# Two of three attention score stages: float32 scores over head-wise widened Q for part of the queries

### Which function is being tuned?

```python
def _L1_attn_a_ref(x, Wq, Wk, Wv, Wo, bo):        # FULL
    ...
    left = x[..., :E // 2]
    q = (left @ Wq.T).reshape(N, S, H, Dh)        # Dh = 4
    k = (left @ Wk.T).reshape(N, S, H, Dh)
    ...
    energy = jnp.einsum('nqhd,nkhd->nqkh', q, k)
    att = jax.nn.softmax(energy / scale, axis=2)
    ...

def _L1_attn_b_ref(x, w_in, b_in, w_out, b_out):  # WINDOW
    ...
    qkv = x @ w_in.T + b_in                       # HD = 8
    ...
    scores = jnp.einsum('bhqd,bhkd->bhqk', q, k) / jnp.sqrt(jnp.asarray(HD, x.dtype))
    i = jnp.arange(s)[:, None]
    j = jnp.arange(s)[None, :]
    allowed = (j <= i) & (j >= i - W)             # W = 128
    scores = jnp.where(allowed[None, None], scores, jnp.asarray(-1000000000.0, x.dtype))
    attn = jax.nn.softmax(scores, axis=-1)
    ...

x = x + _L1_attn_a_ref(_layernorm(x), ...)        # FULL
x = x + _L1_ffn_ref(_layernorm(x), ...)
x = x + _L1_attn_b_ref(_layernorm(x), ...)        # WINDOW
x = x + _L1_ffn_ref(_layernorm(x), ...)
```

### What was edited?

For the first four units of FULL (query tile 0, first head group) and for query tiles 0 and 1 of WINDOW, scores are computed from float32 Q and K with no slots. `QZ` holds Q once per head, multiplied by a 0/1 column that keeps only the rows of that head (feature row r belongs to head r mod 16). So one float32 matmul with K of a key tile as weights gives all heads of a unit at once: 256 columns per key tile in FULL, 512 in WINDOW. `QZ` lies in the memory of `QP`, which the second attention has finished with. `head_q` fills it: four heads per instruction on VectorE for tile 0, one head per instruction on ScalarE for tile 1. ScalarE also copies a float32 K (all of it in FULL, part 0 in WINDOW). WINDOW has no slots for Q of part 0 and no mid and low of it; its second part's transpose and projections move from before the pipeline into its first units. The 40 warm transposes ahead of FULL's loop and the 40 ahead of WINDOW's are gone. Cut to its core:

```diff
@@ -40,7 +40,7 @@
 WARM_NORM, WARM_ROOT, WARM_TOTAL, WARM_DOWN = 25, 15, 20, 30
-WARM_AHEAD = (25, 40, 40)
+WARM_AHEAD = 25
 WARM_GAPS = {"outproj": 7, "turnraw": 8, "ffn_out": 10}
 WARM_INPUT, WARM_LAST = 7, 10
...
@@ -205,6 +208,23 @@
                 ("proj_v", a, p), *places("k", a, p), *qs, *places("q", a, p), *q_out]
     return [("proj_k", a, p), ks[0], ("proj_q", a, p), qs[0], ("mid", "k", a, p), ("mid", "q", a, p), *q_out, ks[1], qs[1], ("low", "k", a, p),
             ("low", "q", a, p), ks[2], qs[2], ("proj_v", a, p), *[e for g in range(2) for what in "kq" for e in places(what, a, p)[g::2]]]
+def own_rows(a, it, hg):
+    return a == WINDOW and part_of(it) == 0 or a == FULL and (it, hg) == (0, 0)
+def wide_by(it):
+    return "dve" if it == 0 else "act"
+def proj_wide_first(a):
+    ks = [("spread_k", a, 0, part) for part in range(3)]
+    return [("proj_k", a, 0), ("wide_q", a, 0), ("head_q", a, 0, 0), ks[0], ("mid", "k", a, 0), ks[1], ("low", "k", a, 0), ks[2],
+            ("head_q", a, 0, 1), ("proj_v", a, 0), *places("k", a, 0), ("head_q", a, 0, 2), ("head_q", a, 0, 3)]
 def ffn(x, p, made, each):
...
@@ -330,12 +350,10 @@
                 order.add(kind, a, 2 * units[k - late][1] + units[k - late][2], *sets)
     ahead = RING if units[0][0] in (POS, FULL) else 0
-    if units[0][0] in (POS, WINDOW):
-        order.add("warm", WARM_AHEAD[units[0][0]])
+    if units[0][0] == POS:
+        order.add("warm", WARM_AHEAD)
     for k in range(ahead):
         scores(k, 0)
-    if units[0][0] == FULL:
-        order.add("warm", WARM_AHEAD[FULL])
     for k in range(last + 1):
         scored, many = k < len(units), units[0][0] != "a"
         tight = scored and units[k][0] == POS and k >= 2
...
@@ -451,6 +469,7 @@
     mid = [out(POS, "xa", "xb", p) + ffn("xb", p, ("outproj", POS, "xb", p), 1 if p == NP - 1 else 2)
            + norm("xb", p, ("ffn_out", "xb", p)) + [("banks", ODD_BANKS)] * (p == NP - 1) + proj(FULL, p) for p in parts]
+    mid[1][1:1] = [("head_q", FULL, 0, g) for g in range(2)]
     per = len(units_of(POS)) // NT
     copies = [(0, 0, later + [("qh_load", 1)]), (2, 3, [("qh_mask", 1, 0), ("qh_mask", 1, 1), ("prep", 2)])]
     for it in range(2, NT):
...
@@ -463,12 +482,13 @@
     attention(order, FULL, [out(FULL, "xb", "xc", p) + losses("xc", p, ("outproj", FULL, "xc", p)) for p in parts])
     order.some(kept_warm(route("xc")))
     ups = [norm("xc", p, ("up", "xc", p)) for p in parts]
-    heads = [proj(WINDOW, p) for p in parts]
-    order.some([("up", "xc", 0), *ups[0][:3], ("up", "xc", 1), *ups[0][3:6], ("warm", WARM_LATE[0]), ups[0][6], *ups[1][:6]])
-    order.some(heads[0] + [("warm", WARM_LATE[1]), ups[1][6]] + heads[1])
-    attention(order, WINDOW, [out(WINDOW, "xc", "xout", p) + losses("xout", p, ("outproj", WINDOW, "xout", p)) for p in parts])
+    first, later = proj_wide_first(WINDOW), proj(WINDOW, 1)
+    order.some([("up", "xc", 0), *ups[0][:3], ("up", "xc", 1), *ups[0][3:6], ("warm", WARM_LATE[0]), ups[0][6], *ups[1][:3]])
+    order.some(first[:3] + ups[1][3:6] + first[3:8] + [first[9], ("warm", WARM_LATE[1])] + [first[8], *first[10:]])
+    attention(order, WINDOW, [out(WINDOW, "xc", "xout", p) + losses("xout", p, ("outproj", WINDOW, "xout", p)) for p in parts],
+              [(0, 2.5, [ups[1][6], *later]), (1, 4, [("head_q", WINDOW, 1, g) for g in range(4)])])
     order.some(kept_warm(route("xout")) + [(kind, *x, p) for p in parts for kind, x in (("up", ("xout",)), ("store", ()))])
     return order.events
...
@@ -538,12 +558,15 @@
         VO = [sb(f"VO{a}", [P, NT, H, VC]) for a in range(3)]
         QH = sb("QH", [P, 2, H, P])
+        QZ = QP[:, :, :].rearrange("p h t -> p (h t)").bitcast(F32).rearrange("p (t h i) -> p t h i", t=2, h=H)
         picks = QO[:, 0:H // 2, :].rearrange("p h t -> p (h t)").bitcast(F32).rearrange("p (h r) -> p h r", h=H)
         MX = sb("MX", [P, RING, BANK], BF16)
         NM = sb("NM", [P, RING, 4], BF16)
         OS = sb("OS", [P, 2, 2 * P])
         rec = sb("rec", [P, 2, HPG])
         AN = [sb(f"AN{a}", [P, NT, E]) for a in range(3)]
+        QW, KW = {FULL: AN[WINDOW][:, :, :].rearrange("p t e -> p (t e)"), WINDOW: Qrest}, QF
         ATT = sb("ATT", [E, T])
         arec = sb("arec", [P, NT])
...
@@ -916,7 +940,13 @@
                 it, hg, q, _ = args
                 nh, ni = shape(a)
                 per_bank = BANK // (nh * ni)
-                if q == 0:
+                if own_rows(a, it, hg):
+                    g = ev.last("head_q", a, it, (HPG * hg + nh * q) // 4)
+                    pe.wait_ge(widened[wide_by(it)], g.c["wide_" + wide_by(it)])
+                    if (it, hg, q) == (0, 0, 0):
+                        pe.wait_ge(split, ev.last("proj_k", a, half if a == FULL else 0).c["split"])
+                elif q == 0:
                     mine = {part_of(jt) for s, jt in keys(a, it).items() if s // per_bank == half}
                     for what, part in [("k", n) for n in sorted(mine)] + [("q", part_of(it))]:
...
@@ -936,7 +966,11 @@
                     if a != POS:
                         h0 = HPG * hg + nh * q
-                        for h in range(nh):
+                        if own_rows(a, it, hg):
+                            ins = pe.matmul(sc[:, s, :, :], KW[0:d_rows(a), P * jt:P * jt + P], QZ[0:d_rows(a), it, h0:h0 + nh, :],
+                                            start=not begun, stop=False, skip_group_check=True)
+                            begun = True
+                        for h in range(0 if own_rows(a, it, hg) else nh):
                             ins = pe.matmul(sc[:, s, h, :], at_tile(KO, jt)[:, h0 + h, :], at_tile(QO, it)[:, h0 + h, :],
                                             start=not begun, stop=False, skip_group_check=True)
                             begun = True
...
@@ -1267,10 +1304,24 @@
                 ins.then_inc(split, 1)
             def proj_q(ev, a, p):
-                high(ev, Q3, a, p, f"bq{a}", QF if a == POS else None)
+                high(ev, Q3, a, p, f"bq{a}", QF if a == POS else QW[FULL] if (a, p) == (FULL, 0) else None)
             def proj_k(ev, a, p):
-                high(ev, K3, a, p, f"bk{a}")
+                if a == FULL:
+                    act.wait_ge(q_stored[p], 16)
+                high(ev, K3, a, p, f"bk{a}", KW if a == FULL or (a, p) == (WINDOW, 0) else None)
+            def wide_q(ev, a, p):
+                copy_out(ev, QW[a][0:d_rows(a), cols(p)], M(ev)[0:d_rows(a), 0:width(p)], ACT.Identity, bias=w(f"bq{a}", d_rows(a)))
+            def head_q(ev, a, it, g):
+                if wide_by(it) != "act":
+                    return
+                for h in range(4 * g, 4 * g + 4):
+                    ins = act.activation(QZ[0:d_rows(a), it, h, :], QW[a][0:d_rows(a), P * it:P * it + P], ACT.Copy,
+                                         scale=w("headof", d_rows(a))[:, h:h + 1])
+                ins.then_inc(widened["act"], 1)
             def weigh(ev, a, g, sets):
                 copy_out(ev, OS[:, g % 2, P * sets[0]:P * sets[-1] + P], M(ev)[:, 0:P * len(sets)])
...
@@ -1485,6 +1536,18 @@
             def proj_k(ev, a, p):
                 rest(ev, Krest, K3, f"bk{a}", a, p)
+            def head_q(ev, a, it, g):
+                if wide_by(it) != "dve":
+                    return
+                rows, hs = d_rows(a), slice(4 * g, 4 * g + 4)
+                if a == FULL:
+                    dve.wait_ge(split, ev.last("proj_q", a, 0).c["split"])
+                else:
+                    dve.wait_ge(*read(ev.last("wide_q", a, 0)))
+                dve.tensor_tensor(QZ[0:rows, it, hs, :], QW[a][0:rows, P * it:P * it + P].unsqueeze(1).broadcast_to([rows, 4, P]),
+                                  w("headof", rows)[:, hs].unsqueeze(2).broadcast_to([rows, 4, P]), ALU.mult).then_inc(widened["dve"], 1)
             def mid(ev, what, a, p):
                 rows, all_, rest_ = d_rows(a), *((K3, Krest) if what == "k" else (Q3, Qrest))
                 dve.wait_ge(*read(ev.last(f"proj_{what}", a, p)))
```

More of the change, by code:

```diff
@@ L72 @@
     ("ident", P), ("wq_a", E), ("wk_a", E), ("wv_a", E), ("bq_a", 1), ("bk_a", 1), ("bv_a", E),
-    ("onehot", IB), ("relwin", RWC), ("relends", 2), ("relpart", 3),
+    ("onehot", IB), ("headof", H), ("relwin", RWC), ("relends", 2), ("relpart", 3),
     ("wq0", E), ("wk0", E), ("wv0", E), ("bq0", 1), ("bk0", 1), ("bv0", E), ("wo0", E), ("bo0", E),
@@ L87 @@
     PREP_COLS += _cols
-FILLS = {"qh_make", "turnx", "turnraw", "a_v", "a_q", "a_k", "a_out", "proj_q", "proj_k", "proj_v", "weigh", "renorm", "unturn", "outproj",
+FILLS = {"qh_make", "turnx", "turnraw", "a_v", "a_q", "a_k", "a_out", "proj_q", "proj_k", "wide_q", "proj_v", "weigh", "renorm", "unturn", "outproj",
          "hidden", "ffn_out", "enc", "dec", "total", "base", "down", "prep_uv", "prep_pr", "prep_u"}
@@ L159, in add @@
         c["dve"] = c.get("dve", 0) + steps
+        if kind == "head_q":
+            by = "wide_" + wide_by(args[1])
```

(11 more changed lines are left out.)

### What does the profiler show before the change?

One profiled execution on the slowest core, in us unless ns is written; L12 is line 12 of the kernel. 1 busy time (PEld: TensorE's weight loads), 2 busy tenths in 40 slices (PEclk: granted clock), 3 DMA queues, 4 the chain that ended last, 5 costly groups with the idle time before them and its releaser, 6 DMA issues.

```text
span 372.9 us, 9768 instructions; the slowest of 8 cores (366.5 to 372.9 us)
## 1 busy us (share of the span) xinstructions
PE 313.9 (84%) x4083; PEld 260.6 (70%) x4083; DVE 230.3 (62%) x622; ACT 156.7 (42%) x356; POOL 39.6 (11%) x62
## 2 busy tenths in 40 slices
PE   8968677999999989878759998897887659997884
PEld 3757567999999878757647676775775637775763
DVE  3575842655554455742558888894568639886555
ACT  6544300433443442453205666565541205544640
POOL 4210004198003000001010000000000110000000
PEclk9999988999999999999978999999998969999999
DMA  6630247440040000012030000000000483000000
GB/s 137 170 141 2 78 114 168 117 111 6 4 114 2 2 2 2 2 30 58 2 84 3 3 2 4 2 2 0 2 3 0 104 170 69 4 2 2 0 2 29
DMA packets 12731, 16.26 MB, mean 44 GB/s; under 512 B 1472, under 2 KB 10560, under 8 KB 12176
## 3 DMA queue, kind: packets, MB, share of 16 engines
q1 hardware_dynamic: 11824, 13.63, 14.8%
q0 software_dynamic: 832, 1.97, 2.5%
q10 hardware_dynamic: 32, 0.04, 0.1%
HBM read 11.24 MB, written 4.39 MB: 42 GB/s over the span
## 4 chain that ended last, share of the span: by engine, by line
PE 62%; DVE 15%; ACT 12%; issue 6%; DMA 3%; SPq 1%; POOL 0%; DVEq 0%; ACTq 0%; POOLq 0%
PE SB L969 10%; PE MB L1082 9%; PE SB L1002 8%; PE SB L940 7%; ACT PT L1206 4%; PE SB L952 4%; DVE MX L1407 3%; PE TB L992 2%; PE TB L853 2%; PE SB L944 2%; ACT sq L1306 2%; PE TB L858 2%; PE SB L866 2%; DVE NM L1415 1%; PE SB L1148 1%
## 5 line engine op out<-in xcount | busy, mean ns | idle before, releaser
L1206 ACT ACTIVATE PT<-SB 128x512 f32<-128x512 f32 x156 | 84.8, 594 | 102.9 <-PE SB L1002 102.8
L1407 DVE TENSOR_REDUCE MX<-SB 128x128 bf16<-128x512 f32 (+3 forms) x122 | 100.1, 825 | 22.0 <-PE SB L940 10.1
L1415 DVE TENSOR_REDUCE NM<-TB 128x2 bf16<-128x256 bf16 (+2 forms) x83 | 38.7, 467 | 35.6 <-PE TB L992 35.1
L1002 PE MATMUL SB<-negident_b,NM 128*128 128x256 bf16 (+1 forms) x372 | 49.7, 261 | 6.4 <-DVE NM L1415 6.3
L969 PE MATMUL SB<-QH,W 128*128 128x128 f32 x320 | 48.4, 288 | 0.0
L940 PE MATMUL SB<-QO,KO 128*128 128x128 bf16 x368 | 35.1, 230 | 14.1 <-DMA QO<-slots_q 6.4
L940 PEld LDWEIGHTS SB<-QO,KO 128*128 128x128 bf16 x368 | 23.1, 101 | 27.1 <-issue 14.2
L969 PEld LDWEIGHTS SB<-QH,W 128*128 128x128 f32 x320 | 41.0, 194 | 0.0
L1002 PEld LDWEIGHTS SB<-negident_b,NM 128*128 128x128 bf16 x372 | 31.3, 99 | 13.3 <-DVE NM L1415 9.3
L1082 PE MATMUL MB<-PT,VO 128*16 128x128 f32 x1088 | 36.5, 274 | 1.8 <-DVE Krest L1479 0.8
L853 PE MATMUL TB<-ident_b 128*128 128x128 bf16 x479 | 32.3, 223 | 1.5 <-ACT rs L1221 1.5
(11 more groups left out here) (226 smaller groups left out, 411.9 us busy)
## 6 DMA issues: line engine op xcount, KB each, us to landing
QH<-q_scratch SPq DMA_DIRECT2D x3, 1024.0 KB, 8.0
W<-packed_dram SPq DMA_DIRECT2D x1, 1874.0 KB, 12.5
W<-packed_dram SPq DMA_DIRECT2D x1, 932.0 KB, 6.9
slots_k<-K SPq DMA_DIRECT2D x4, 192.0 KB, 3.1
slots_q<-Q SPq DMA_DIRECT2D x4, 192.0 KB, 3.2
PT<-packed_dram SPq DMA_DIRECT2D x1, 640.0 KB, 7.7
slots_k<-K SPq DMA_DIRECT2D x4, 128.0 KB, 2.7
slots_q<-Q SPq DMA_DIRECT2D x4, 128.0 KB, 3.6
```

The source lines that it names most:

```text
L1002: ins = pe.matmul(dst, NM[:, r, i:i + 1].broadcast_to([P, P]), negident_b[:, :].unsqueeze(1).broadcast_to([P, reps, P]), start=False, stop ...
L1206: act.activation(probs(a, 2 * it + hg)[:, t, h0:h0 + nh, i0:i0 + ni], slots(a, r)[:, t, :, :], ACT.Exp, scale=8.0 ** -0.5).then_inc(draine ...
L1407: ins = dve.tensor_reduce(dst, src, AX.X, ALU.max)
L1415: dve.tensor_reduce(NM[:, r, 0:q], TB[:, 0:P * q].rearrange("p (q j) -> p q j", q=q), AX.X, ALU.max).then_inc(rowmax_ready, 1)
```

### How fast was the old version?

| what | value |
|---|---|
| time, median of 3 runs | 377.11 us (375.24 to 378.4) |
| the profiled execution's own time | 374.69 us |
| span of its slowest core in the trace | 372.9 us |
| TensorE busy | 313.9 us (84%) |
| VectorE busy | 230.3 us (62%) |
| ScalarE busy | 156.7 us (42%) |
| TensorE idle just before L940 (scores), in sum | 14.1 us |

### What happened to the run time?

The kernel now needs 1.6% more time.

The changed kernel is slower: 383.03 us (median of 4 runs, 380.44 to 383.39) against 376.48 us of the kernel before in the same session; the ratio is 1.0158 with a 95% interval of 1.0107 to 1.0209. The profiled execution took 382.99 us, with spans of 375.0 to 381.2 us by core, against 366.5 to 372.9.

The account below looks back on a forecast made before the run. The prediction took waits for slot DMAs to hold up the starts of FULL and WINDOW, their removal being paid in TensorE time. Gains of 2.1 and 1.7 us sum to 3.8, giving 373.4 us, range 369.5 to 378.

Parts of the forecast that it names:

- the price of FULL's new score matmuls: FULL's start: 0.43 us per 256-column float32 matmul, 1.7 us per unit instead of about 0.45, three units some 5 us.
- Removing the wait: FULL's start: without the slot wait the fourth unit comes about 3.3 us earlier, gives back 1.2, so 2.1 us net.
- The way to slower: WINDOW: clock falls while VectorE fills QZ, half-speed float32 scores add up to 6 us, 380 in all; slower by over 1%: 0.11.
- the lead: WINDOW's start: without the slot wait the first column maximum comes near 296 us instead of 303.5, 7.5 us earlier.
- what it gives back: WINDOW: part 1's projections take VectorE about 2.8 us, and tile 1's units are 5.2 us dearer, partly hidden.
- the lead should still have been 1.7 us: WINDOW: query tile 2 starts 1.7 us earlier than before, after the costs of part 1 and tile 1.
- Tile 1's four units: WINDOW, tile 1: TensorE becomes the limit at about 3.3 us per unit against 2.0, 5.2 us dearer for four units.
- 0.22 us for the four slot matmuls of a key tile: WINDOW, tile 1: each unit's old scores cost 2 x 0.22 us, against 2 x 0.86 with float32.
- Tile 0 cost more: WINDOW, tile 0: its idle time takes part of the 5.2 us, as VectorE needs only 0.68 us per reduction.

### Why was the prediction wrong?

The forecast was 373.4 us, a gain of 3.8 us by its own sum; the kernel took 383.03 us, where the kernel before took 376.48. The step that failed is the price of FULL's new score matmuls: it was taken at full clock, and nothing was said of what keeps the clock up there. Point by point:

- **The main cause is TensorE's granted clock in FULL.** The forecast had FULL's three first units score in "some 5 us", with 0.43 us for a float32 matmul of 256 columns, a duration taken from a projection that ran at 2.4 GHz. On core 0 the three units took 11.2 us (185.34 to 196.51), and ten matmuls 8.85. In the profiled execution the float32 scores on 64 rows found the clock at 1.2 GHz (cores 0 to 3), or saw it fall within 0.8 us of their start (cores 4 to 7), and it did not come back while they ran: it was low for 17.1 to 23.9 us on all eight cores, until 2.5 to 5.6 us after the last of them. From FULL's last projection to its ninth unit it took 32.5 us instead of 26.2, where 2.1 us less were forecast. With FULL's part undone the kernel took 0.9973 of the time before; with FULL's part alone it took 1.0194. With the same matmuls over 128 rows (the added rows of Q cleared to zero) the stretch fell to 25.3 us, and with 40 bfloat16 transposes of 128 rows ahead of the 64-row matmuls to 28.8. That it is the clock and not the work is shown.
- **Removing the wait pays where the clock stays up; the size fits in part by luck.** On the cores whose clock stayed up, the stretch took 23.6 us (128 rows, five cores of two executions) and 23.8 us (64 rows, one core) against 26.0 to 26.5 before: 2.2 to 2.9 us less, where 2.1 were forecast. But the stretch before holds 6.8 to 10.3 us of low clock, which the forecast did not count. With FULL's part undone, the two cores with only 3.4 us of it took 25.0 and 25.6 us, the others 25.9 to 26.9. So a part of the gain is clock and not the wait.
- **The way to slower had the right engine and the wrong place.** The forecast named a fall of the clock, in WINDOW, while VectorE fills QZ, and put up to 6 us and 380 us in all on it. In WINDOW the clock was up under the scores; the low stretch there, 295.9 to 299.3 us on core 0, hit only what stands ahead of them (two projections took 1.94 us instead of 1.10). That FULL then lost 6.3 us, close to the 6 named for WINDOW, is chance. What was not asked was what lifts the clock in FULL: the change also took out 40 bfloat16 transposes there, and put the 64-row work in their place.
- **WINDOW: the lead was right, what it gives back was not.** The first column step came 7.0 us after the first projection instead of 14.3, a lead of 7.3 where 7.5 was forecast. At tile 2 the lead should still have been 1.7 us, a judgement and not the sum of the terms beside it (7.5 less 2.8 and 5.2, part of it hidden); with WINDOW's part alone the stage from its first projection to tile 2 took 32.5 us against 31.6 before, and the whole kernel about the same time. Tile 1's four units cost less than forecast: 10.3 us from its first exponential to tile 2's, against 9.1, so 1.2 more and not 5.2. The forecast had 0.22 us for the four slot matmuls of a key tile, which stands in no row; they took 0.40. Tile 0 cost more: from the first column step to tile 1's first exponential it went from 9.9 us to 15.8 on core 0. The first unit's second reduction came 3.5 us after its first step (306.30 after 302.77), instead of 1.4 (304.88 after 303.49), as part 1's projections on TensorE and their splitting on VectorE stand between them in program order. That this order is the reason is read from the timeline; no run moved it.
- **A term was left out: what the copies for the float32 scores cost ahead of FULL.** ScalarE's float32 copy of K delays the release of the PSUM bank of FULL's first projection by 0.42 us. The timeline shows it on core 0, before (0.79 us idle) and after (1.21):

```profile
162.18 1.07 PE L1082 MATMUL MB<-PT,VO 128*16 128x128 f32 x32 [0.79 <-DVE Krest L1479]
```

```profile
159.54 0.46 ACT L1303 ACTIVATE QF<-MB,zero_col 64x256 f32<-64x256 f32 x1
...
160.50 1.07 PE L1119 MATMUL MB<-PT,VO 128*16 128x128 f32 x32 [1.21 <-DVE Krest L1530]
```

  On seven of eight cores a low-clock stretch of 3.4 to 6.8 us followed, between 158 and 172 us; before, and with FULL's part undone, no core had one there, and in the four other executions with these copies three to five cores had one. Copies and clock together made the stage from FULL's first projection to its last 26.0 us instead of 24.3. On the one core of that execution that kept the clock it was 25.1, so by the timeline about half is the copies and half the clock; no run took the copies away alone. The widening of Q there (two VectorE instructions of about 0.64 us) cost nothing by itself: on that core (5) the 17.1 us from the matmuls on the second attention's exponentials at 165.55 (167.06 before) to the last projection are as long as before.

The Trainium skill, page "TensorE: Matmul & The Clock Gate", Part 1, says that TensorE is throttled by default and that "activity releases the throttle", set by how busy it has been recently. Before, that fits on core 0: the clock fell behind the slot wait, with 1.03 of 4.00 us busy, and came back under 128-row work. After, it does not fit if activity is read as busy time: from 184 to 196 us TensorE was busy all 12 us at a granted clock of 0.50. The measurement decides: here a busy engine was not enough, and work on 64 rows did not bring the clock back as work on 128 rows did.

### What carries over to other kernels?

Where a change swaps one kind of TensorE work for another, read the granted clock of the stretch, not only the busy time, and take the price of a matmul from rows at the clock that it will meet. Ask what raises the clock now, and whether the change removes it: here 40 transposes that looked like filler and took 2.4 us were worth more than that; put back ahead of the 64-row scores, they brought the kernel from 1.0158 to 1.0086 of the time before. Look at every core too: the slowest sets the time, so a clock that only some cores lose costs all of it. A removed wait also has to be followed to the next steady point: in WINDOW 7.3 us of lead were gone 20 us later, and by the timeline the work that the wait had covered still had to be done.

### What did the runs show of the hardware?

- Float32 matmuls over 64 rows, some 16 us of them with almost nothing idle (185.3 to 201.5 us on core 0), did not lift TensorE from 1.2 GHz; the low clock lasted 17.1 to 23.9 us by core. The same stream over 128 rows, of which 64 were multiplied with zeros, was back at 2.4 GHz after 3.4 to 6.8 us of low clock. The number of rows mattered, and not the number of non-zero values in Q, which was the same.
- With 40 bfloat16 transposes of 128 rows ahead, a clock that was up stayed up under the 64-row stream on six of eight cores, and on the two others fell 7.6 and 7.8 us after its start. What distinguishes these cores is open.
- WINDOW's float32 scores, 128 rows with 15 of 16 values of Q zero, ran at 2.4 GHz throughout on all eight cores of the changed kernel's profiled execution. In three other executions the first of them began at half clock on some cores, for at most 1.9 us, and the clock rose under them.
- A gap of 1.21 us instead of 0.79 in an otherwise busy stretch went with a clock fall within 2.3 us of its end on three to seven of eight cores in five executions, and on none in the two executions without it. That the gap causes the fall was not tried by itself.
